# Layer two's attention: key-values times output weights first, queries last

## What was changed

It reassociates the attention: transposed key-values times the output weights come first, as one matrix of 256 features by 512 columns, and the queries are multiplied with that matrix at the end. The features of the queries are computed tile by tile; those of the second tile, their exponent, turn and cut, stand behind the first tile's result in the queues of the engines. The denominator, the reciprocal and the residual with the aggregation (`mixed1`) are likewise made tile by tile. Banks and semaphores follow.

```diff
@@ -112,7 +112,7 @@
 LN = (("ln0", 2), ("ln1", 2), ("ln2", 2), ("ln3", 2), ("ln5", 2))
 CUTS = (("ln0", 2), ("fold", 4), ("q", 1), ("k", 1), ("v", 2), ("rows", 1), ("pr_a", 1), ("adj", 2), ("kv", 1), ("pr_b", 1),
         ("z", 2), ("ln1", 2), ("h0", 2),
-        ("ln2", 2), ("sup", 2), ("k1", 2), ("q1", 2), ("kp", 1), ("v1", 2), ("qp", 1), ("kv1", 2), ("y1", 2),
+        ("ln2", 2), ("sup", 2), ("k1", 2), ("q1", 2), ("kp", 1), ("v1", 2), ("kv1", 2), ("qp0", 1), ("y1", 2), ("qp1", 1),
         ("ln4", 2), ("ln5", 2))
 SERIES = {
     "bn": LN, "mv": LN, "var": LN, "rstd": LN, "xn": NORMS,
...
@@ -144,7 +144,7 @@
 
     if i < FFN1:
         return (("v_done", 2), ("g_b_done", 1), ("o_done", 2), ("ffn0_up", 2),
-                ("ffn0_out", 2), ("s_done", 2), ("k1_done", 2), ("q1_done", 2), ("v1_done", 2), ("p1_done", 2))[i]
+                ("ffn0_out", 2), ("s_done", 2), ("k1_done", 2), ("q1_done", 2), ("v1_done", 2), ("kvp_done", 2))[i]
     kind, g = FFN1_ORDER[i - FFN1]
     return f"ffn1_{kind}", 2 * g + 2
 
...
@@ -265,6 +265,12 @@
         def halves(b):
             return b[:, :].rearrange("p (m c) -> p m c", m=2)
 
+        def query_cols(t, tt):
+            return t[:, :].rearrange("p (c t) -> p c t", c=2)[:, :, tt * P:(tt + 1) * P]
+
+        def query_bank(tt):
+            return bank[6][:, tt * T:(tt + 1) * T].rearrange("p (c t) -> p c t", c=2)
+
         def folded(t, n, h):
 
             return t[:, :].rearrange("p (m c) -> p m c", m=KT)[:, 2 * h:2 * h + 2, n * T:(n + 1) * T]
...
@@ -734,14 +740,14 @@
             turned_out("k1_done", (2, 3), K1)
             turned_out("q1_done", (4, 5), Q1)
 
-            def features(n, name, b):
+            def features(n, name, banks, tts):
 
                 pe.wait_ge(sem(f"{name}_lo"), nth(f"{name}_lo", 2))
-                for tt in range(NT):
+                for tt in tts:
                     for kt in range(KT):
                         a = slice(n * 1024 + kt * T + tt * P, n * 1024 + kt * T + (tt + 1) * P)
                         f = slice(ST_FEAT + kt * M1, ST_FEAT + (kt + 1) * M1)
-                        ins = mm3(bank[b][:, tt * M1:(tt + 1) * M1], wide_hi[:, a], wide_lo[:, a], st_hi[:, f],
+                        ins = mm3(bank[banks[tt]][:, tt * M1:(tt + 1) * M1], wide_hi[:, a], wide_lo[:, a], st_hi[:, f],
                                   st_lo[:, f], kt == 0, kt == KT - 1)
                 ins.then_inc(sem(f"{name}_feat"), 1)
 
...
@@ -754,13 +760,13 @@
                 ins.then_inc(sem(f"{name}_norm"), 1)
 
             pe.wait_ge(sem("raw_used"), RAW_STATIC - UNSPLIT + 1)
-            features(0, "k1", 6)
+            features(0, "k1", (6, 6), range(NT))
             norms("k1", flat(xn), 0)
             pe.wait_ge(sem("q1_f"), nth("q1_f", 2))
             pe.wait_ge(sem("q1_fs"), 2)
             for tt in range(NT):
                 tokens_out("v1_done", (4, 5), V1, tt)
-            features(1, "q1", 2)
+            features(1, "q1", (2, 3), (0,))
             pe.wait_ge(sem("k1_nb"), 1)
             norms("q1", fa, 8)
             pe.wait_ge(sem("sup_lo"), nth("sup_lo", 2))
...
@@ -774,36 +780,47 @@
                 ins = pe.matmul(bank[7][:, 0:M1], ones[:, :], kf_lo[:, a], start=False, stop=(tt == NT - 1))
             ins.then_inc(sem("ksum1_done"), 1)
             pe.wait_ge(sem("v1_lo"), nth("v1_lo", 2))
-            for m in range(2):
-                if m == 1:
-                    for tt in range(NT):
-                        pe.wait_ge(sem("qp"), tt + 1)
-                        for c in range(2):
-                            ins = pe.transpose(bank[3][:, c * T + tt * P:c * T + (tt + 1) * P],
-                                               fb[:, tt * M1 + c * P:tt * M1 + (c + 1) * P], ident[:, :])
-                    ins.then_inc(sem("qp_turned"), 1)
+            for kt in range(KT):
                 for tt in range(NT):
-                    a = slice(tt * M1 + m * P, tt * M1 + (m + 1) * P)
-                    b = slice(tt * D, (tt + 1) * D)
-                    ins = mm3(bank[(6, 2)[m]][:, :], kf_hi[:, a], kf_lo[:, a], v_hi[:, b], v_lo[:, b], tt == 0,
-                              tt == NT - 1)
-                ins.then_inc(sem("kv1_done"), 1)
-            aggregate("agg1_done", 1, 0)
-            pe.wait_ge(sem("qp_lo"), nth("qp_lo", 1))
+                    a = slice(tt * D + kt * P, tt * D + (kt + 1) * P)
+                    b = slice(tt * M1, (tt + 1) * M1)
+                    ins = mm3(bank[(6, 3)[kt // 2]][:, (kt % 2) * T:(kt % 2 + 1) * T], v_hi[:, a], v_lo[:, a],
+                              kf_hi[:, b], kf_lo[:, b], tt == 0, tt == NT - 1)
+                if kt % 2 == 1:
+                    ins.then_inc(sem("kv1_done"), 1)
+            aggregate("agg1_done", 1, 0, (0,))
+
+            def turn_queries(tt):
+                pe.wait_ge(sem("qp"), tt + 1)
+                for c in range(2):
+                    ins = pe.transpose(bank[6][:, tt * T + c * P:tt * T + (c + 1) * P],
+                                       fb[:, tt * M1 + c * P:tt * M1 + (c + 1) * P], ident[:, :])
+                ins.then_inc(sem("qp_turned"), 1)
+
+            def out_parts(tt):
+                return [(qf_hi[:, m * T + tt * P:m * T + (tt + 1) * P], qf_lo[:, m * T + tt * P:m * T + (tt + 1) * P],
+                         v_hi[:, m * D:(m + 1) * D], v_lo[:, m * D:(m + 1) * D]) for m in range(2)]
+
+            weights_ready(pe, PROJ1)
+            pe.wait_ge(sem("kv1_hi"), nth("kv1_hi", 2))
+            parts = token_parts(xT_hi, xT_lo, PROJ1, 0)
+            early(bank[4][:, :], parts, "a")
             pe.wait_ge(sem("kv1_lo"), nth("kv1_lo", 2))
-            for kt in range(KT):
-                for m in range(2):
-                    a = slice(m * D + kt * P, m * D + (kt + 1) * P)
-                    b = slice(m * T, (m + 1) * T)
-                    ins = mm3(bank[4 + kt // 2][:, (kt % 2) * T:(kt % 2 + 1) * T], xT_hi[:, a], xT_lo[:, a],
-                              qf_hi[:, b], qf_lo[:, b], m == 0, m == 1)
-                if kt % 2 == 1:
-                    ins.then_inc(sem("y1_turned"), 1)
+            turn_queries(0)
+            after_low(bank[4][:, :], parts, "a", "kv1_lo", 2).then_inc(sem("kvp_done"), 1)
+            grouped(bank[5][:, :], token_parts(xT_hi, xT_lo, PROJ1, 1), "a", "kv1_lo", 2).then_inc(sem("kvp_done"), 1)
+            pe.wait_ge(sem("qp0_lo"), nth("qp0_lo", 1))
+            pe.wait_ge(sem("y1_lo"), nth("y1_lo", 1))
+            parts = out_parts(0)
+            mm3(bank[2][:, :], *parts[0], True, False)
+            aggregate("agg1_done", 1, 0, (1,))
+            pe.wait_ge(sem("y1_hi"), nth("y1_hi", 2))
+            grouped(bank[2][:, :], parts[1:], "b", "y1_lo", 2, False).then_inc(sem("p1_done"), 1)
+            features(1, "q1", (2, 3), (1,))
             aggregate("agg1_done", 1, 1, (1,))
-            weights_ready(pe, PROJ1)
-            pe.wait_ge(sem("y1_hi"), nth("y1_hi", 2))
-            for tt in range(NT):
-                grouped(bank[2 + tt][:, :], token_parts(v_hi, v_lo, PROJ1, tt), "a", "y1_lo", 2).then_inc(sem("p1_done"), 1)
+            turn_queries(1)
+            pe.wait_ge(sem("qp1_hi"), nth("qp1_hi", 1))
+            grouped(bank[3][:, :], out_parts(1), "a", "qp1_lo", 1).then_inc(sem("p1_done"), 1)
 
 
             def router_and_f(tag, b, t0, t1, split, n):
...
@@ -1041,16 +1058,24 @@
             for tt in range(NT):
                 high("v1", v_hi[:, tt * D:(tt + 1) * D], xn[:, tt, :], "v1_f", tt + 1)
             act.wait_ge(sem("q1_nb"), 1)
-            act.wait_ge(sem("q1_feat"), 1)
-            for tt in range(NT):
-                act.activation(fb[:, tt * M1:(tt + 1) * M1], bank[2][:, tt * M1:(tt + 1) * M1], ACT.Exp,
+
+            def query_exp(tt):
+                act.wait_ge(sem("q1_feat"), tt + 1)
+                act.activation(fb[:, tt * M1:(tt + 1) * M1], bank[2 + tt][:, tt * M1:(tt + 1) * M1], ACT.Exp,
                                bias=nrm[:, 1, tt:tt + 1]).then_inc(sem("qp"), 1)
+
+            def high_query(tt):
+                high(f"qp{tt}", query_cols(qf_hi, tt), query_bank(tt), "qp_turned", tt + 1, M1 ** -0.5)
+
+            query_exp(0)
+            for h in range(2):
+                high("kv1", xT_hi[:, h * D:(h + 1) * D], bank[(6, 3)[h]][:, :], "kv1_done", h + 1)
             high_block(12)
-            high("qp", qf_hi[:, :], bank[3][:, :], "qp_turned", 1, M1 ** -0.5)
+            high_query(0)
             for m in range(2):
-                high("kv1", xT_hi[:, m * D:(m + 1) * D], bank[(6, 2)[m]][:, :], "kv1_done", m + 1)
-            for h in range(2):
-                high("y1", v_hi[:, h * 512:(h + 1) * 512], bank[4 + h][:, :], "y1_turned", h + 1)
+                high("y1", v_hi[:, m * D:(m + 1) * D], bank[4 + m][:, :], "kvp_done", m + 1)
+            query_exp(1)
+            high_query(1)
             for tt in range(NT):
                 act.wait_ge(sem("ln4_turned"), nth("ln4_turned", tt + 1))
```

(39 more changed lines are left out.)

## What the kernel has to compute

```python
def _prm_exp(x, w):
    xd = 0.5 * jnp.sum(x * x, axis=-1, keepdims=True)
    wtx = jnp.einsum('btd,md->btm', x, w)
    return jnp.exp(wtx - xd) / math.sqrt(w.shape[0])
qkv = x @ w_qkv.T + b_qkv
k, q, v = jnp.split(qkv, 3, axis=-1)
kp = _prm_exp(k, w_feat)          # 256 tokens x 256 features
qp = _prm_exp(q, w_feat)
denom = jnp.einsum('btm,bm->bt', qp, kp.sum(axis=1))[..., None]
kptv = jnp.einsum('btd,btm->bdm', v, kp)
y = jnp.einsum('btm,bdm->btd', qp, kptv) / (denom + 1e-08)
y = y @ w_proj.T + b_proj
...
x = x + _L1_gnn_ref(xn, edge_index, edge_weight, L1_gnn_weight, L1_gnn_bias) + _L1_mix_ref(xn[None], ...)[0]
x = x + _L1_ffn_ref(_layernorm(x, axis=-1)[None], ...)[0]   # begins with a layer norm of its own
```

## The kernel as it stood

| what | before |
|---|---|
| time, median of 3 runs | 271.3 us |
| time of the profiled execution | 271.78 us |
| its span in the profile | 270.0 us |
| TensorE (PE) busy | 262.3 us, 97% of the span |
| VectorE (DVE) busy | 209.6 us, 78% |
| ScalarE (ACT) busy | 135.4 us, 50% |
| GpSimd (POOL) busy | 17.5 us, 6% |
| granted TensorE clock | 1.0 of full speed |
| chain that ended last, share on PE | 91% |

### Profiler output for the unedited kernel

One profiled execution on the slowest core, in us unless ns is written; L12 is line 12 of the kernel. 1 busy time (PEld: TensorE's weight loads), 2 busy tenths in 40 slices (PEclk: granted clock), 3 DMA queues, 4 the chain that ended last, 5 costly groups with the idle time before them and its releaser, 6 DMA issues.

```text
span 270.0 us, 4303 instructions
## 1 busy us (share of the span) xinstructions
PE 262.3 (97%) x1585; PEld 226.6 (84%) x1585; DVE 209.6 (78%) x396; ACT 135.4 (50%) x204; POOL 17.5 (6%) x30
## 2 busy tenths in 40 slices
PE   7899999999999989999999999999999999999995
PEld 6699988887776779988868989889898998989883
DVE  6999899777797678867878999996855868684074
ACT  4597756356344074596135875554345543442011
POOL 4100000000100109000020000000000000000010
PEclk9999999999999999999999999999999999999999
DMA  6894540400334219323500636874454740000002
GB/s 183 325 363 193 222 155 0 158 0 0 155 115 142 96 53 388 108 113 112 201 0 4 235 113 223 364 297 169 155 180 158 284 144 11 0 0 0 2 0 78
DMA packets 6798, 37.13 MB, mean 138 GB/s; under 512 B 1493, under 2 KB 1749, under 8 KB 2560
## 3 DMA queue, kind: packets, MB, share of 16 engines
q1 hardware_dynamic: 6640, 36.91, 37.5%
q10 hardware_dynamic: 144, 0.03, 0.1%
HBM read 36.42 MB, written 0.52 MB: 137 GB/s over the span
## 4 chain that ended last, share of the span: by engine, by line
PE 91%; DMA 3%; DVE 3%; issue 1%; POOL 1%; SPq 1%; ACT 0%; DVEq 0%; POOLq 0%
PE bank L386 21%; PE bank L387 20%; PE bank L388 20%; PE bank L454 5%; PE bank L404 4%; PE bank L393 4%; PE bank L395 3%; DMA raw<-stream 3%; PE bank L453 3%; PE bank L466 3%; PE bank L429 2%; DVE bnst L1105 1%; PE bank L652 1%; PE bank L421 1%; PE bank L873 1%
## 5 line engine op out<-in xcount | busy, mean ns | idle before, releaser
L1130 DVE TENSOR_TENSOR w_lo<-raw,w_hi 128x2048 fp32r<-128x2048 f32 x30 | 68.3, 2286 | 13.0 <-ACT w_hi L904 12.9
L904 ACT ACTIVATE w_hi<-raw 128x2048 fp32r<-128x2048 f32 x30 | 57.2, 1914 | 18.9 <-PE bank L388 18.9
L386 PE MATMUL bank<-xT_hi,w_hi 128*128 128x256 f32 x176 | 50.5, 287 | 0.0
L387 PE MATMUL bank<-xT_lo,w_hi 128*128 128x256 f32 x176 | 49.7, 282 | 0.0
L388 PE MATMUL bank<-xT_hi,w_lo 128*128 128x256 f32 x176 | 49.6, 282 | 0.0
L386 PEld LDWEIGHTS bank<-xT_hi,w_hi 128*128 128x128 f32 x176 | 33.6, 191 | 0.8 <-DVE w_lo L1130 0.3
L387 PEld LDWEIGHTS bank<-xT_lo,w_hi 128*128 128x128 f32 x176 | 33.6, 191 | 0.4
L388 PEld LDWEIGHTS bank<-xT_hi,w_lo 128*128 128x128 f32 x176 | 33.6, 191 | 0.0
L386 PE MATMUL bank<-w_hi,wide_hi 128*128 128x512 f32 x80 | 31.8, 397 | 0.0
L387 PE MATMUL bank<-w_lo,wide_hi 128*128 128x512 f32 x80 | 31.6, 395 | 0.0
L388 PE MATMUL bank<-w_hi,wide_lo 128*128 128x512 f32 x80 | 31.6, 395 | 0.0
(11 more groups left out here) (323 smaller groups left out, 562.2 us busy)
## 6 DMA issues: line engine op xcount, KB each, us to landing
raw<-stream SPq DMA_DIRECT2D x33, 1024.0 KB, 4.8
xs<-x SPq DMA_DIRECT2D x2, 256.0 KB, 3.2
rows<-rows SPq DMA_DIRECT2D x1, 512.0 KB, 9.9
rows<-rows SPq DMA_DIRECT2D x1, 256.0 KB, 5.0
out<-xs SPq DMA_DIRECT2D x1, 256.0 KB, 2.0
out<-xs SPq DMA_DIRECT2D x2, 128.0 KB, 1.8
b2s<-b SPq DMA_DIRECT2D x1, 128.0 KB, 7.3
wf2s<-wf SPq DMA_DIRECT2D x1, 128.0 KB
```

Of the source, the lines that this page charges most:

```text
L386: pe.matmul(o, a_hi, b_hi, start=first, stop=False)
L387: pe.matmul(o, a_hi, b_lo, start=False, stop=False)
L904: act.activation(w_hi[i % SLOTS][:, :], raw[:, r % RAWS, :], ACT.Copy).then_inc(sem("hi_cut"), 1)
L1130: dve.tensor_tensor(w_lo[i % SLOTS][:, :], raw[:, raw_index(i) % RAWS, :], f32(w_hi[i % SLOTS][:, :]), ALU.subtract).then_inc(sem("raw_use ...
```

## Timing with the edit

About level: a run takes 0.42% more time than it did.

The changed kernel takes 272.56 us (median of 17 runs, 272.15 at the lowest) against 271.33 us (17 runs, 271.28 at the lowest). The ratio is 1.0042, with a 95% interval of 1.0021 to 1.0062: slower by about 1.1 us (0.0042 x 271.33), by the interval 0.6 to 1.7 us.

What follows compares the result with a forecast made beforehand. Bound: TensorE's queue up to the second tile's projection, then an unoverlapped chain from the second residual sum. That sum moves from 138.36 to 138.95, 0.6 later, all reaching the end: 271.9 us, range 271.1 to 272.6.

Steps and rivals of the forecast that it cites:

- the second residual sum 0.6 us later: Second token tile's residual sum, end of attention: forecast at 138.95 us instead of 138.36, all of it reaching the end.
- nothing is saved in work: Attention matmuls on TensorE: 24 of 256 columns and 36 of 512 in either order, so only waits can be won.
- half of the removed 1.4 us turns into a wait: TensorE before the column sums: waiting for negated query norms, they start near 122.55 instead of 123.27; 0.7 won, 0.7 lost.
- VectorE's queue: Between the residual sums: normalization about 3.0 us, low part 0.35, denominator with reciprocal 0.6; second sum at 138.5 to 139.0.
- the gaps on TensorE: TensorE up to the second result: gaps as large as before, old ones replaced by one at second-tile queries; result at 138.8.
- The other side: Second tile's query steps all hide, old gaps vanish without successor: sum near 138.2, time 271.1 us; faster by over 0.2%: 0.12.

## Afterwards

### Why the prediction was right, and where its size was off

**Main cause.** The forecast was 271.9 us, with the second residual sum 0.6 us later and nothing behind it to take that back. The kernel became slower because a whole tile of query work was put between the two residual sums. They were 3.01 us apart before and are 4.45 apart now. Counted from the end of the low parts of the values on VectorE, which the change doesn't touch, the first sum comes 0.40 us earlier, but the second comes 1.04 later (17.10 against 16.06), and the end of the span 1.0 later (148.7 against 147.7): all of it reaches the end. With that query work moved back ahead of the first result, and the new order of the products kept, the sums were again 3.01 apart, the second came 0.41 later than before, and the time was 1.0017 of the kernel before instead of 1.0042. So 0.63 of the 1.04 is the deferral and 0.41 the new order. The intervals of these two ratios overlap (1.0001 to 1.0033 and 1.0021 to 1.0062), so the division rests on the traces, one of each kernel.

**It costs on both engines.** With only the features and the exponent of the second tile moved back ahead of the first result, the sums were still 4.26 apart, because VectorE formed the low part of the queries behind the normalization and TensorE waited 1.04 us for it. With only VectorE's low part and denominator left out, they were 4.47 apart, and VectorE waited 1.32 us for TensorE. So neither step gained anything: the second sum came at 17.52 and at 17.11, against 17.10.

**The new order itself costs about 0.4 us.** With the new order kept and all query work of both tiles ahead of the first result, both sums came 0.41 us later than before. It doesn't change the number of matmuls, but it puts 30 of the attention's matmuls with 512 columns ahead of the first tile's result, where before 24 were enough: 1.4 us more at 0.23 each. Against that stand three matmuls of the aggregation that go behind the first result (0.7), and TensorE's gaps up to that result, which shrink from 0.70 to 0.33. That leaves an estimate of 0.3 of the 0.41; none of these was varied by itself. The cheap second result that the order buys was ready 1.07 us before VectorE could use it, since VectorE needs about 3.0 us from the first sum until the tile is normalized.

**Right: nothing is saved in work, and half of the removed 1.4 us turns into a wait.** Half of the query features, 12 matmuls or 1.4 us, leave the stretch ahead of the column sums. The forecast said that the column sums would then wait for the query norms, which hang on VectorE, and would start 0.7 us earlier instead of 1.4. In the chain of waits they begin 0.85 earlier (0.12 us behind the values' low parts instead of 0.97), and their first matmul takes 0.39 instead of 0.12, which leaves 0.58.

**Right: VectorE's queue.** The forecast had VectorE, with the normalization, the queries' low part and one denominator to do behind the first sum, ready for the second sum between 138.5 and 139.0 in the time of the trace before. It was ready 16.67 us behind the values' low parts, which is 138.97 there.

**Mis-sized: the gaps on TensorE.** The forecast took the gaps of TensorE to be as large as before, and the second result 0.7 to 0.8 us later. It came 1.39 later (17.08 against 15.69; before, its last four matmuls ended at 136.91 + 1.08 = 137.99 us). The old gaps, pauses and slower first matmuls together, were 0.70 in all: 0.37 at the transposed product and 0.33 at the output weights. The new ones, apart from the one before the column sums, are 1.18: 0.33 at the product with the output weights, 0.12 at the second turn (0.34 against 0.22 at the first), and 0.73 at the second tile's queries, of which 0.46 is the wait for ScalarE's cut and 0.27 the slower first matmul behind it. These 0.48 more are most of the 0.7 by which the result came later than forecast; the rest is 0.1 at the column sums and 0.1 in the matmuls. So the second sum waited 0.44 us for TensorE on top of VectorE's own work. This is the difference between the forecast 0.6 and the measured 1.04 in the trace; the medians say 1.1 to 1.2 with an interval of 0.6 to 1.7. The measured 272.56 us lies within the forecast range by only 0.04 us: the direction and the mechanism were forecast, but that the time stayed inside the range is partly luck.

**The other side did not come.** The strongest way to a faster kernel was that every query step hides and the old gaps vanish without a successor, for 271.1 us. Not every query step hid: exponent, turn and cut of one tile depend on each other and on the features just made, and the aggregation put between them covers the exponent but not the cut.

The page "Perfetto Trace Analysis" of the Trainium skill says under "Optimizing Scalar/DVE Operations" that, where ScalarE or VectorE isn't saturated but holds up other engines, breaking up instructions may let work complete sooner. The trace of the change, which makes the query steps tile by tile, agrees for the first tile, 0.40 us sooner, and not for the second, 1.04 later: here the second one sets the end. With the cuts and denominators still made tile by tile but nothing deferred, the first sum came 0.41 later, so the first tile's gain goes with the deferral and not with the breaking up.

### What to carry to other kernels

Where two tiles run through the same serial tail, the second tile's end counts; work deferred behind the first tile's result is moved into that tail, and an earlier first result pays only if the distance to the second doesn't grow by more. Before work is moved out of a stretch, look at what it hides there: if another engine's chain ends the stretch, part of the time saved comes back as a wait, here about half of 1.4 us. And when two engines both receive deferred work, removing one engine's part alone may show nothing, as here; undo both before judging either.

### What the runs showed of the hardware

The span carries the time of the first weight block one to one: that transfer took 8.05, 7.41, 8.00 and 8.38 us in the traces of before, of the change, and of the two runs that moved query work back ahead of the first result, and the values' low parts ended 111.64 to 111.70 us behind its end in all four. So two spans of nearly the same length can hide a difference of 0.6 us, as those of before and of the change did.

In the profiled run of the kernel that left out VectorE's part of the second tile that distance was 113.29 us (124.12 less 10.83), 1.6 more, after a transfer of 8.23. There the granted TensorE clock fell to 0.50, the lower of its two levels, 1.2 GHz, between 11 and 12 us and rose again between 15 and 16. The windows view of its first microseconds (stretch: us, busy us of PE, PEld, DVE, ACT and POOL with counts, granted clock, DMA share, GB/s):

```profile
10.00:11.00 1.00, 0.04 (x1) 0.07 (x1) 1.00 (x4) 0.91 (x2) 0.39 (x1) 1.00 1.00 398
11.00:12.00 1.00, 1.00 (x9) 1.00 (x9) 1.00 (x4) 0.51 (x1) 0.00 (x0) 0.87 1.04 422
12.00:13.00 1.00, 1.00 (x5) 0.90 (x5) 1.00 (x6) 0.69 (x2) 0.00 (x0) 0.50 1.04 401
...
15.00:16.00 1.00, 1.00 (x8) 0.96 (x8) 0.90 (x3) 0.86 (x3) 0.00 (x0) 0.92 1.02 377
```

Before the fall TensorE had stood still for 1.20 us, waiting for that block (busy 0.04 us between 10 and 11):

```profile
10.96 1.23 PE L472 MATMUL bank<-small_raw,raw 128*128 128x64 f32 x8 [1.20 <-DMA raw<-stream]
```

In the four other traces the clock stayed at 1.00 behind the same wait, and there it was shorter: 1.02 us before, 0.39 with the change, 0.97 with the second tile's features and exponent moved back. With all of that tile's query work moved back it was 0.82 us, although the block came later still (8.38 us of transfer):

```profile
11.12 1.07 PE L472 MATMUL bank<-small_raw,raw 128*128 128x64 f32 x8 [0.82 <-DMA raw<-stream]
```

TensorE was at work longer there, because its first products ran slower (0.63 us for 512 columns at 6.24, against 0.40 before) although the granted clock reads 1.00; why isn't shown. So the clock fell only behind the longest standstill of the five. That its length decides is not shown by one case. The fall lies ahead of the attention and has no part in the comparisons above.
